# Causal masking without mask matmuls in a four-layer attention and expert kernel

## The edit

The mask matmuls are gone in both score products, and each score matmul opens its own bank. In the causal kinds, VectorE's maximum becomes one instruction that adds a mask from SBUF (zeros, with the triangle in the last 128 columns), scales by -1, takes the minimum, and writes the masked scores back to PSUM. In the second product nothing is masked ahead of the exponential; GpSimd sets the masked triangles of the four heads' diagonal blocks in `wide` to zero, one instruction for each group and key tile (128 in the program), and "av" waits for GpSimd instead of ScalarE. The guessed durations and the ordering numbers of the plan are others, so the order of tasks on all engines differs.

```diff
-LEAD, GRAIN, SWITCH = 47976, 100, 0
-SOON = {...}
+LEAD, GRAIN, SWITCH = 2970, 1, 0
+SOON = {...}
...
-    put("mask_qk", np.where(i[None, :] > i[:, None], np.float32(NEG), np.float32(0)))
-    put("mask_kq", np.where(i[:, None] > i[None, :], np.float32(NEG), np.float32(0)))
+    put("mask_end", np.concatenate([np.zeros((P, T - P), np.float32),
+                                    np.where(i[None, :] > i[:, None], np.float32(NEG), np.float32(0))], 1))
...
-PASS, TURN, ROWS = 216, 430, 880
+PASS, TURN, ROWS = 216, 436, 896
+CUT = 750
+MASKED = 45
...
         def span(n):
-            return PASS * n // QT + (106 if kind != "ffn" else 0)
+            return 14 + PASS * n // QT
...
-                    add("dve", name, 65 + 133 * n, ("pe", name), ("dve", ("fold", s, L, g - 1)) if g else None,
+                    add("dve", name, 65 + 133 * n + (MASKED if kind != "ffn" else 0), ("pe", name), ("dve", ("fold", s, L, g - 1)) if g else None,
...
-                add("pe", name, 4 * PASS * w // QT + 60, ("act", ("v", *here)), ("act", ("st", s, L, g, kt, GH - 1)), prev)
+                done = ("act", ("st", s, L, g, kt, GH - 1))
+                if kind != "ffn":
+                    add("pool", ("cut", s, L, g, kt), CUT, done)
+                    done = ("pool", ("cut", s, L, g, kt))
+                add("pe", name, 4 * PASS * w // QT + 120, ("act", ("v", *here)), done, prev)
...
-                add("pe", h, 3 * PASS, ...)
+                add("pe", h, 3 * 228, ...)
...
-            add("pe", o, 16 * PASS + 30, ...)
+            add("pe", o, 3600, ...)
...
+                        if what == "cut":
+
+                            g, kt = name[3:]
+                            pool.wait_ge(st_done, read("scores", "st", s, L, g, kt, GH - 1))
+                            tri = wide[:, PLAN.slot["av", s, L, g, kt], :, kt * P:(kt + 1) * P]
+                            pool.affine_select(tri, tri, pattern=[[0, GH], [1, P]], compare_op=ALU.is_ge,
+                                               fill=zero, base=0, channel_multiplier=-1).then_inc(cut, 1)
...
-                            if kind != "ffn":
-                                pe.matmul(bank[:, n - P:n], ident_bf[:], mask_bf[:, 0, :], start=True,
-                                          stop=False, skip_group_check=True)
                             pe.matmul(bank[:, 0:n], q[:, qt * P:(qt + 1) * P], k[:, 0:n],
-                                      start=(kind == "ffn"), stop=True, skip_group_check=True)\
+                                      start=True, stop=True, skip_group_check=True)\
                                 .then_inc(sm_full, 1)
...
-                            if kind != "ffn":
-                                pe.matmul(bank[:, lo:lo + P], ident_bf[:], mask_bf[:, 1, :], start=True,
-                                          stop=False, skip_group_check=True)
                             pe.matmul(bank[:, lo:T], k[:, kt * P:(kt + 1) * P], q[:, lo:T],
-                                      start=(kind == "ffn"), stop=True, skip_group_check=True)\
+                                      start=True, stop=True, skip_group_check=True)\
                                 .then_inc(st_full, 1)
...
-                            pe.wait_ge(st_done, read("scores", "st", s, L, g, kt, GH - 1))
+                            if kind == "ffn":
+                                pe.wait_ge(st_done, read("scores", "st", s, L, g, kt, GH - 1))
+                            else:
+                                pe.wait_ge(cut, count("cuts", "cut", s, L, g, kt))
...
-                            dve.tensor_reduce(nmax[:, s, j, qt:qt + 1],
-                                              bank_of(*name)[:, 0:n], AX.X, ALU.max,
-                                              negate=True).then_inc(sm_done, 1)
+                            scores, low = bank_of(*name)[:, 0:n], nmax[:, s, j, qt:qt + 1]
+                            if kind == "ffn":
+                                dve.tensor_reduce(low, scores, AX.X, ALU.max, negate=True).then_inc(sm_done, 1)
+                            else:
+
+                                dve.tensor_tensor_reduce(scores, scores, c("mask_end")[:, T - n:T],
+                                                         -1.0, 3e38, ALU.add, ALU.min, low).then_inc(sm_done, 1)
```

More of the change, by code:

```diff
@@ L42 @@
 M_ROW_LAT = 96
-LEAD, GRAIN, SWITCH = 47976, 100, 0
-SOON = {"apply": -88373, "av": 10395, "be2": -17408, "bias": 63213, "cT": 77115, "end": 9923,
[4 rows of a table removed]
+LEAD, GRAIN, SWITCH = 2970, 1, 0
+SOON = {"apply": -110119, "av": -82908, "be2": 7025, "bias": 162380, "cT": 478725, "cut": -138081,
+        "end": -57173, "fold": 691030, "gT": -2528, "gate": -796136, "h": -772172, "lift": 361691,
[4 rows of a table added]
 def constants():
@@ L221, in sequence_tasks @@
                 k = FC * e + ch - 1
-                add("pe", h, 3 * PASS, ("dve", ("split", *here)), ("pe", ("h", s, L, k // FC, k % FC)) if k >= 0 else None)
+                add("pe", h, 3 * 228, ("dve", ("split", *here)), ("pe", ("h", s, L, k // FC, k % FC)) if k >= 0 else None)
                 add("act", h, 575, ("pe", h), ("act", ("h", s, L, k // FC, k % FC)) if k >= 0 else None)
             o = ("o", s, L, e)
-            add("pe", o, 16 * PASS + 30, ("act", h), ("pe", ("o", s, L, e - 1)) if e else None)
+            add("pe", o, 3600, ("act", h), ("pe", ("o", s, L, e - 1)) if e else None)
             add("dve", o, 1060, ("pe", o), ("dve", ("o", s, L, e - 1) if e else ("be2", *here)))
@@ L242 @@
                "stats": ("dve", ("norm", "wo", "sum")), "applied": ("dve", ("apply",)),
-               "folds": ("dve", ("fold",)), "shifts": ("act", ("lift",)), "spreads": ("act", ("spread",)),
+               "folds": ("dve", ("fold",)), "cuts": ("pool", ("cut",)), "shifts": ("act", ("lift",)), "spreads": ("act", ("spread",)),
                "zs": ("dve", ("z",)), "z_highs": ("act", ("split",)), "z_lows": ("dve", ("split",)),
@@ L398, in hybrid_kernel @@
         cst = sb("cst", [P, CONST.shape[1]])
-        ident_bf = sb("ident_bf", [P, P], BF16)
-        mask_bf = sb("mask_bf", [P, 2, P], BF16)
         small = sb("small", [P, 128])
@@ L545, in _ @@
                 dve.wait_ge(loaded_small, n_loads[loaded_small])
-                step(dve.tensor_copy(ident_bf[:], c("ident")))
-                step(dve.tensor_copy(mask_bf[:, 0, :], c("mask_qk")))
-                step(dve.tensor_copy(mask_bf[:, 1, :], c("mask_kq")))
                 step(dve.tensor_copy(bq_m2[0:96, :], small[0:96, 64:65]))
@@ L667, in hybrid_kernel @@
         normed = sem("normed")
+        cut = sem("cut")
         spread = sem("spread")
@@ L684, in hybrid_kernel @@
         turn_sems = [x_in, misc_full, misc_done, st_full, st_done, sm_full, sm_done, av_done, o_copied,
-                     parts, spread, normed, folded, shifted, z_ready, z_high, z_low, logits, exped,
+                     parts, spread, normed, cut, folded, shifted, z_ready, z_high, z_low, logits, exped,
                      gdiff, gated, var_ready,
@@ L729, in _ @@
                 def _(pool):
+                    zero = pool.to_reg(0.0)
                     for name in PLAN.order["pool"]:
@@ L1247, in hybrid_kernel @@
             nc.all_engine_barrier()
-PREP_REP = 8 + 5 + 3 + 6
+PREP_REP = 8 + 2 + 3 + 6
 PREP_BLOCKD = PREP_REP + 2
```

## The computation

```python
# latent attention (L0_attn_a) and causal attention (L0_attn_b), per head
att = jnp.einsum('bhql,bhkl->bhqk', q_for_k, k_lat) * L ** (-0.5)
causal = jnp.tril(jnp.ones((T, T), dtype=bool))
att = jnp.where(causal[None, None], att, -jnp.inf)
att = jax.nn.softmax(att, axis=-1)
y_lat = jnp.einsum('bhqk,bhkl->bhql', att, v_lat)
...
# ffn layer: the same softmax without the causal line, then 8 experts on every token, gated by the top 2
h = jax.nn.gelu(out1 * msk @ We1[e] + be1[e], approximate=False)
o = h @ We2[e] + be2[e]
acc = acc + o * gate
...
x = x + attn_a(ln(x)); x = x + ffn(ln(x)); x = x + attn_b(ln(x)); x = x + ffn(ln(x))
```

## Where the time went without the edit

| what | value |
|---|---|
| time, median of 3 runs | 1768.9 us (1768.82 to 1773.37) |
| profiled execution, span | 1770.0 us |
| TensorE matmuls busy | 1654.1 us (93%), 9666 matmuls |
| VectorE busy | 1098.7 us (62%) |
| ScalarE busy | 1071.9 us (61%) |
| GpSimd busy | 43.5 us (2%), 45 instructions |
| mask matmuls L822 | x512, 118.8 us, mean 232 ns |
| mask matmuls L840 | x512, 118.6 us, mean 232 ns |
| VectorE maximum L1101, all widths | x1024, 559.0 us, mean 585 ns |
| VectorE maximum L1101, 128x512 | x640, mean 684 ns |
| GpSimd memset of 128x4096 f32 | x2, mean 3515 ns |
| mean granted TensorE clock | 0.964 |

### Its profile

How to read it: one execution, slowest core, us unless ns; L and a number is a source line. 1 busy time by engine, 2 the same in 40 slices (tenths; PEclk the granted TensorE clock), 3 DMA queues, 4 the chain that set the end, 5 groups by cost and what they waited for, 6 DMA issues and landing times. The chain is left out here.

```text
span 1770.0 us, 28625 instructions
## 1 busy us (share of the span) xinstructions
PE 1654.1 (93%) x9666; PEld 1017.9 (58%) x9666; DVE 1098.7 (62%) x2686; ACT 1071.9 (61%) x1918; POOL 43.5 (2%) x45
## 2 busy tenths in 40 slices
PE   3798999999999999999949989999999999999997
PEld 2344445456885554568834434545678665545686
DVE  6673876883447787853237569677634578687242
ACT  1364557776557767876315545687764577777742
POOL 0000000000000000000000000010000000000000
PEclk8898989999999999999979899899999999999999
DMA  5000000000000000000000000000000000000000
GB/s 138 12 1 1 1 1 1 1 1 1 1 1 1 1 1 1 1 1 1 7 20 1 1 1 1 1 1 1 1 1 1 1 1 1 1 1 1 1 7 7
DMA packets 15036, 10.10 MB, mean 6 GB/s; under 512 B 6304, under 2 KB 12720, under 8 KB 14896
## 3 DMA queue, kind: packets, MB, share of 16 engines
q1 hardware_dynamic: 14672, 8.22, 1.7%
q0 software_dynamic: 224, 0.00, 0.0%
HBM read 7.17 MB, written 1.05 MB: 5 GB/s over the span
## 5 line engine op out<-in xcount | busy, mean ns | idle before, releaser
L1101 DVE TENSOR_REDUCE nmax<-ps 128x1 f32<-128x512 f32 (+3 forms) x1024 | 559.0, 585 | 117.3 <-PE ps L824 109.9
L947 ACT ACTIVATE wide<-ps 128x512 f32<-128x512 f32 (+3 forms) x1024 | 487.7, 522 | 206.1 <-PE ps L842 197.6
L824 PE MATMUL ps<-k_ops,q_lat 128*128 128x512 f32 (+7 forms) x640 | 266.4, 420 | 3.5 <-ACT wide L947 2.2
L842 PE MATMUL ps<-q_lat,k_ops 128*128 128x512 f32 (+3 forms) x640 | 253.5, 410 | 1.3 <-ACT wide L947 1.3
L998 ACT ACTIVATE wide<-ps,be_sb 128x512 f32<-128x512 f32 x256 | 167.5, 693 | 141.6 <-PE ps L888 138.4
L895 PE MATMUL ps<-we_sb,wide 128*128 128x128 f32 x2048 | 241.3, 276 | 3.7 <-ACT wide L998 1.6
L895 PEld LDWEIGHTS ps<-we_sb,wide 128*128 128x128 f32 x2048 | 235.3, 192 | 16.1 <-ACT wide L998 13.9
L854 PE MATMUL ps<-wide,va 128*16 128x512 f32 (+3 forms) x2048 | 230.7, 525 | 6.3 <-ACT wide L947 5.4
L1215 DVE SCALAR_TENSOR_TENSOR ctxs<-ps,gates,ctxs 128x128 f32<-128x128 f32 x256 | 72.0, 344 | 216.8 <-PE ps L895 216.8
L938 ACT ACTIVATE part<-ps,cst 128x512 fp32r<-128x512 f32 x160 | 109.7, 687 | 110.4 <-PE ps L781 108.3
L824 PE MATMUL ps<-k_ops,q_x 128*128 128x512 f32 (+3 forms) x384 | 164.8, 430 | 2.1 <-ACT wide L947 1.1
(11 more groups left out here) (182 smaller groups left out, 1833.6 us busy)
## 6 DMA issues: line engine op xcount, KB each, us to landing
wide<-L_ffn_We_dram SPq DMA_DIRECT2D x1, 2048.0 KB, 10.5
xs<-L_attn_a_x_dram SPq DMA_DIRECT2D x4, 256.0 KB, 3.4
out_dram<-xs SPq DMA_DIRECT2D x4, 256.0 KB, 2.3
cst<-const_dram SPq DMA_DIRECT2D x1, 691.0 KB, 4.2
wide<-L_attn_a_c_attn_w_dram SPq DMA_DIRECT2D x1, 192.0 KB, 4.2
wide<-L_attn_b_w_qkv_dram SPq DMA_DIRECT2D x1, 192.0 KB, 4.3
rows<-L_ffn_ln_g_dram SPq DMA_DIRECT2D x2, 64.0 KB
rows<-L_ffn_ln_b_dram SPq DMA_DIRECT2D x2, 64.0 KB
```

Source lines behind the costliest of these rows:

```text
L824: pe.matmul(bank[:, 0:n], q[:, qt * P:(qt + 1) * P], k[:, 0:n], start=(kind == "ffn"), stop=True, skip_group_check=True)\
L842: pe.matmul(bank[:, lo:T], k[:, kt * P:(kt + 1) * P], q[:, lo:T], start=(kind == "ffn"), stop=True, skip_group_check=True)\
L947: act.activation(wide[:, slot, j, lo:T], bank_of(*name)[:, lo:T], ACT.Exp, scale=scale).then_inc(st_done, 1)
L1101: dve.tensor_reduce(nmax[:, s, j, qt:qt + 1], bank_of(*name)[:, 0:n], AX.X, ALU.max, negate=True).then_inc(sm_done, 1)
```

## Forecast, written ahead of the run

The prediction took TensorE's pitch of matmul starts as the bound: 1769 - 108 (masks) + 25 (VectorE) + 8 (waits and gaps) = 1694 us, less about 14 us for the reordered plan, so 1680 us, range 1645 to 1720 us.

## Measured

Change in run time: -3.6%.

The changed kernel takes 1709.8 us (median of 4 runs, 1704.02 to 1712.60) against 1771.1 us before in the same comparison: ratio 0.964, 95% interval 0.9621 to 0.9659, so 61 us less. Its profiled execution has a span of 1711.0 us and a mean granted clock of 0.969.

What follows compares the result with a forecast made beforehand.

Steps and rivals of the forecast that it cites:

- a mask costs about 0.105 us, 108 us for 1024: On TensorE: mean price of a mask matmul over the four score widths, 108 us given back for 1024.
- the 0.12 us that the forecast used: On TensorE: assumed pitch of 128-wide matmuls alone, against 0.18 us with a mask, pricing that mask at 0.06 us.
- The reading behind it: TensorE bounds the kernel: busy 1654.1 of 1770.0 us, mostly waiting for nobody, so the pitch of matmul starts counts.
- VectorE's extra work: Masked maxima on VectorE: some 60 ns more for each of 512 instructions, adding 31 us.
- the 25 us: Latent layer with little beside it: removing TensorE work runs into VectorE, busy 32.19 of 40 us; 25 us of gain lost.
- The 8 us taken off: Value products behind GpSimd's 128 triangle passes: each delayed under a microsecond, mostly covered; 8 us for exposed waits and gaps.
- The 14 us credited to the new order: Whole plan: reordering may regain about 14 us of TensorE's idle 116 us.
- The strongest way to a slower kernel: GpSimd triangle passes take 3 us, probability buffers run out, TensorE waits 1.2 us at each of 128: about 1815 us; slower 0.06.

## Afterwards

### Why the forecast held, and which of its steps did not

The forecast was 1680 us within 1645 to 1720, and faster at 0.92. The kernel took 1709.8 us against 1771.1: the direction was right, and the range held it near its upper end. Of a gain of 89 us (1769 to 1680), 61 came.

**The main cause.** The kernel is faster because 1024 mask matmuls have left TensorE's queue. Putting them back into the changed kernel, with everything else in the same order, took 1759.5 us: they cost 49.8 us, 0.049 us each. The other 12 us of the 61 (1771.1 to 1759.5; 14 us by the kernel before in the same comparison) came with the masks still in, so they belong to the changed order, net of the new work of VectorE and GpSimd. The gain hangs on that order: the changed kernel ordered with the old numbers took 1745.9 us, 36 us more. But the ordering numbers are worth nothing by themselves: given to the kernel before, with its own tasks, they make a third order, and it took 1815.9 us, 43 us more than before.

**The step that failed: a mask costs about 0.105 us, 108 us for 1024.** The forecast took the distance between starts in a stretch where TensorE runs without a break, and held it for every place. In such a stretch it was even a little low, because a 128-wide score matmul alone occupies TensorE for 0.06 us; the 0.12 us that the forecast used is the distance of expert matmuls. But in the new order the masks cost 49.8 us and not 108, and taking them out of the kernel before, in its old order, with nothing put in their place, brought only 41 us (1731.9 us). Even with the forecast's own deductions for waits, 25 and 8 us, the masks were to give 75 us. Two things take the rest, the second of them most.

- A sixth of the masks were almost free. Behind a value product, and behind a projection whose weights have 64 rows, the weights of a score matmul are loaded in the open, and the mask with its shorter load stood in that place: a score matmul between two value products took 0.45 us with its mask and 0.43 us alone. This holds for 178 of the 1024 masks, with a median of 0.02 us. Behind transposes, row products, expert matmuls and projections from 128 rows the mask cost its full 0.11 to 0.13 us.
- Where a mask did take time, TensorE without it arrives earlier and waits. In one group of the causal layer 38 score matmuls took 11.51 us with masks and 10.25 us without, while 38 masks at 0.12 us are 4.6 us; TensorE's listed waits for maxima and exponentials in that piece grow from 0.5 to 1.2 us when the masks go. Of 668 masks behind another score matmul only 355 gave back 0.10 us or more. The clock is not the reason: in the stretch with the first sequence's causal layer, where it was granted in full with masks and without, 203 masks cost 12.0 us, 0.059 us each. That the whole remainder is waiting is inferred: TensorE's listed idle time grew only from 125 us with the masks put back to 139 us without.

**The reading behind it.** The forecast took TensorE for the bound because it is busy for 93% of the span and waits for nobody in most of it. That was too strong: with 1024 matmuls gone it is still busy for 92% of a span that is 59 us shorter, since the listed durations of overlapping matmuls (0.40 us for a 512-wide one that takes 0.23 us of the queue) cover its short waits. The Trainium skill says in "Perfetto Trace Analysis", section "Identifying the Most-Contended Engine", that the busy share of matmuls is a poor measure of how close a kernel is to its roofline; these 93% and 92% agree.

**The deductions.** The forecast took off 25 us because VectorE gets slower and is nearly full in the latent layer. VectorE's extra work was smaller than assumed, 19.3 us of busy time and not 31. Nor is VectorE the single pace: with the masked maxima cut to 128 columns, 113 us less work, the kernel took 1698.9 us, 11 us less; with the exponentials cut to 128 columns 1695.5 us; with both 1688.1 us. So the 25 us stood for too little lost time, and for a cause that explains only a part of it. The 8 us taken off for waits behind GpSimd's passes and for gaps are not contradicted: a triangle pass takes 638 ns, and without the passes the kernel took 1705.6 us, 4 us less, which is within the noise. The 14 us credited to the new order agree with the 12 to 14 us measured with the masks put back, but by luck: the forecast had no row for them and wanted them from TensorE's 116 us of idle time, while the kernel with the masks put back is idle for 125 us.

**The strongest way to a slower kernel**, triangle passes of 3 us, did not come: they took 0.64 us each.

**What stays open.** What paces the masked layers when VectorE and ScalarE both have less to do was not isolated. The candidates are the hand-overs between engines that each go through a fixed list, and TensorE's clock: in the first latent layer, with masks out in the old order, the stretch kept its length (115 and 116 us), and its granted clock was 0.84 instead of 0.92. The four executions of that kernel took 1723.3 and 1727.1 us at mean clocks of 0.961 and 0.958, and 1736.8 and 1737.9 us at 0.952 and 0.954, so the clock goes with part of its time; whether it is a cause of the lost time or follows the added waits no run tells. In the causal layer the clock was 1.00 and time was lost all the same.

### What to carry to other kernels

Price an instruction by the distance between starts at every kind of place where it stands, and by how often each occurs, not in one dense stretch: here 0.12 us there meant 0.049 us on average. When the engine that seems to be the bound loses work, ask at once who is waited for next; here VectorE and ScalarE, 62 to 65% busy on average, were waited for: in the group read line by line, the first listed wait came after 13 score matmuls. And in a kernel whose order is fixed ahead, a change and its new order are one change: test them together and apart, as here 36 of the 61 us were lost in another order. Ordering numbers are not an order: to see what an order is worth, put the removed instructions back and keep the order.

### What the runs showed of the hardware

- A score matmul next to a value product (weights 128x16) takes TensorE about 0.1 us more on each such side: a 512-wide one takes 0.23 us between others of its kind and 0.43 us between two value products. Behind a projection from 64 rows (weights 64x128) a 128-wide one takes 0.16 instead of 0.06 us. In both cases the trace of the changed kernel shows the load of weights starting with its matmul (561.68), while between two score matmuls it starts 0.12 us ahead (564.26 and 564.38). Behind transposes no such cost shows: from the last transpose to what follows a 512-wide score matmul it is 0.34 us, of which the transpose takes its usual 0.11. The same holds behind row products and projections from 128 rows. The Trainium skill says in "TensorE: Matmul & The Clock Gate", section "Architectural detail: the array is 16× 32×32, not 1× 128×128", that TensorE's queue can pull loads of weights ahead of matmuls in flight; this trace agrees between score matmuls, and behind value products it shows the load starting only with its matmul.
- The combined add and minimum is listed as two instructions, 702 and 140 ns at 512 columns, but these overlap: it added net 38 ns to VectorE's busy time per masked maximum (19.3 us over 512), with a second operand from SBUF and a write of up to 512 columns to PSUM.
- GpSimd's triangle pass over 128x512 elements takes 638 ns and is hidden almost everywhere: leaving out 81.4 us of it brought 4 us, which is within the noise.
